# VectorE divides by the sums of a half of the heads ahead of the next phi and the next mask

## What was changed

On VectorE alone, the division of half 0 of chunk c-1 goes ahead of the slot's first phi unit and of the mask of half 0 of chunk c; the division of half 1 goes from behind the mask of half 1 to ahead of the third phi unit. No instruction is added, removed or resized, and the programs of the other engines are unchanged.

```diff
                 for c in SLOTS:
                     M = c // MC + 1
                     s4 = 4 * (c % MC)
+                    if 0 <= c - 1 < NCH:
+                        divide(c - 1, 0)
                     if M < NM:
                         phi(M, s4)
                     if 0 <= c < NCH:
                         masked(c, 0)
-                    if 0 <= c - 1 < NCH:
-                        divide(c - 1, 0)
                     if M < NM:
                         phi(M, s4 + 1)
                     if 0 <= c - 1 < NCH and not last(c - 1):
                         s_add(c - 1)
+                    if 0 <= c - 1 < NCH:
+                        divide(c - 1, 1)
                     if M < NM:
                         phi(M, s4 + 2)
                     if 0 <= c < NCH:
                         masked(c, 1)
-                    if 0 <= c - 1 < NCH:
-                        divide(c - 1, 1)
                     if M < NM:
                         phi(M, s4 + 3)
```

## What the kernel has to compute

```python
xn = _layernorm(x, axis=-1)            # x: (32, 2048, 1024)
# attention
q, k, v = xn @ Wq.T, xn @ Wk.T, xn @ Wv.T          # 16 heads of 64
phi_q = elu(q) + 1; phi_k = elu(k) + 1
# scan over the positions of a sequence
S = S + phi_k[..., :, None] * v[..., None, :]
z = z + phi_k
num = einsum('bhd,bhde->bhe', phi_q, S)
den = sum(phi_q * z, axis=-1, keepdims=True) + EPS
attn = (num / den) @ Wo.T + bo
# linear layer with weights unfolded from small factors G1, G2
out_real = x_real @ W_real.T - x_imag @ W_imag.T + bias_real
out_imag = x_real @ W_imag.T + x_imag @ W_real.T + bias_imag
y = x + attn + concatenate([out_real, out_imag])
```

## The kernel as it stood

| | |
|---|---|
| median of 2 runs | 1369.35 us (1368.39 to 1370.32) |
| profiled execution: its own time | 1368.16 us |
| span of its slowest core (core 4) | 1366.6 us |
| spans of the cores | 1362.4 to 1366.6 us |
| granted TensorE clock of the cores | 0.986 to 0.990 |
| busy: PE, DVE, ACT, POOL | 92%, 63%, 19%, 17% |
| chain that ended last: PE, DVE, issue, ACT | 72%, 14%, 7%, 3% |

### Its profile

One profiled execution on the slowest core, in us unless ns is written; L12 is line 12 of the kernel. 1 busy time (PEld: TensorE's weight loads), 2 busy tenths in 40 slices (PEclk: granted clock), 3 DMA queues, 4 the chain that ended last, 5 costly groups with the idle time before them and its releaser, 6 DMA issues.

```text
span 1366.6 us, 26583 instructions; the slowest of 8 cores (1362.4 to 1366.6 us)
## 1 busy us (share of the span) xinstructions
PE 1256.4 (92%) x9088; PEld 587.1 (43%) x9088; DVE 865.8 (63%) x1501; ACT 260.2 (19%) x513; POOL 237.8 (17%) x180
## 2 busy tenths in 40 slices
PE   0468999999999999999999999999999999999987
PEld 0123444444444444444444444444444444444433
DVE  2487666676666667666766666676666666655533
ACT  0122121122122222211222122122212122211100
POOL 7700111111020101101110111111011101111112
PEclk9989999999999999999999999999999999999999
DMA  9993555445545544644554445445445544432333
GB/s 192 193 160 86 125 132 126 110 115 136 107 114 131 133 110 108 136 112 115 125 136 110 113 130 134 107 111 135 110 112 132 134 109 83 98 90 78 78 95 107
DMA packets 262514, 162.85 MB, mean 119 GB/s; under 512 B 220912, under 2 KB 237296, under 8 KB 262384
## 3 DMA queue, kind: packets, MB, share of 16 engines
q1 hardware_dynamic: 245744, 152.76, 46.3%
q0 software_dynamic: 16640, 8.39, 5.2%
HBM read 85.56 MB, written 33.55 MB: 87 GB/s over the span
## 4 chain that ended last, share of the span: by engine, by line
PE 72%; DVE 14%; issue 7%; ACT 3%; DMA 2%; DVEq 1%; SPq 1%; ACTq 0%
PE bG L305 24%; PE bG L334 16%; PE bG L338 16%; PE bG L318 9%; DVE sc_sb L514 5%; DVE att_tok L530 3%; ACT esc L453 2%; DMA xn_fm<-xn_pre 2%; PE bN L407 2%; PE bN L375 2%; DVE esc L505 2%; PE bS L363 1%; PE bN L351 1%; DVE rec_t L526 1%; DVE x_res L564 1%
## 5 line engine op out<-in xcount | busy, mean ns | idle before, releaser
L305 PE MATMUL bG<-xn_fm,wt_Wk 128*128 128x512 bf16 x1024 | 244.5, 383 | 48.5 <-DMA xn_fm<-xn_pre 48.5
L505 DVE TENSOR_SCALAR esc<-esc 128x512 bf16<-128x512 bf16 x256 | 139.3, 544 | 221.1 <-ACT esc L453 221.1
L453 ACT ACTIVATE esc<-bG 128x512 bf16<-128x512 f32 x256 | 152.5, 597 | 652.3 <-PE bG L305 652.3
L305 PE MATMUL bG<-xn_fm,wt_Wq 128*128 128x512 bf16 x1024 | 244.9, 383 | 13.8 <-DVE phi_q L507 8.2
L318 PE MATMUL bG<-wt_Wv,xn_fm 128*128 128x512 bf16 x1024 | 247.0, 385 | 0.0
L334 PE MATMUL bG<-m_sb,xn_fm 128*128 128x512 bf16 x1024 | 243.5, 381 | 0.0
L338 PE MATMUL bG<-wt_Wo,att_fm 128*128 128x512 bf16 x1024 | 241.9, 379 | 0.0
L210 POOL CAST s_bf<-s_f 128x520 bf16<-128x520 f32 x60 | 37.2, 620 | 1093.3 <-DVE s_f L546 934.2
L552 DVE TENSOR_TENSOR x_res<-bG,x_res 128x512 f32<-128x512 f32 x128 | 88.6, 692 | 139.6 <-PE bG L338 139.0
L305 PEld LDWEIGHTS bG<-xn_fm,wt_Wk 128*128 128x128 bf16 x1024 | 94.5, 98 | 152.5 <-issue 52.7
L514 DVE TENSOR_TENSOR sc_sb<-bS,mask 128x1024 bf16<-128x1024 f32 x128 | 155.6, 1215 | 6.9 <-PE bN L375 6.4
(11 more groups left out here) (36 smaller groups left out, 556.5 us busy)
## 6 DMA issues: line engine op xcount, KB each, us to landing
x_ln<-x SPq DMA_DIRECT2D x64, 512.0 KB, 6.2
x_res<-x SPq DMA_DIRECT2D x64, 512.0 KB, 7.1
y<-x_res SPq DMA_DIRECT2D x64, 512.0 KB, 3.0
pk_tok<-phi_k SPq DMA_TRANSPOSE x512, 2.4
wt_Wk<-Wk POOLq DMA_DIRECT2D x4, 512.0 KB, 27.9
wt_Wq<-Wq POOLq DMA_DIRECT2D x4, 512.0 KB, 47.4
wt_Wv<-Wv POOLq DMA_DIRECT2D x4, 512.0 KB, 59.9
wt_Wo<-Wo POOLq DMA_DIRECT2D x4, 512.0 KB, 74.3
```

What stands on the lines that cost most here:

```text
L305: mm = pe.matmul(bG[g][:, :], wt[w][:, kc, 128 * i:128 * (i + 1)], xn_fm[M % 3][:, kc, :], start=(kc == 0), stop=(kc == 7))
L453: act.activation(esc[t % 4][:, :], bG[bank["qk", M, u]][:, :], AF.Exp).then_inc(act_exp, 1)
L505: dve.tensor_scalar(e[:, :], e[:, :], 1.0, None, ALU.min).then_inc(dve_min, 1)
```

## On the chip

Faster: a run takes 2.8% less time than it did.

The changed kernel takes 1331.09 us (median) against 1369.94 us for the kernel before: ratio 0.9723, 95% interval 0.971 to 0.9735. That is 2.8% faster; 1347 us had been forecast, with 1339 to 1358 as the range. The profiled execution took 1331.56 us, the span of its slowest core (core 1) is 1330.0 us.

The account below looks back on a forecast made before the run. TensorE was taken to set the time, nearly without a gap except ahead of the state update. 1369.4 - 23.5 (gap closed) + 1.5 (next wait) gave about 1347 us, range 1339 to 1358.

Parts of the forecast that it names:

- 22 us net: Whole kernel: 23.5 us won from the gap ahead of the state update, less 1.5 us for the next wait.
- The first and last slots: TensorE's waits at the start and end: some of the 32.1 us in 57 waits, set aside without a price.
- The gap of a middle slot: TensorE ahead of the state update: waits 0.42 us for VectorE's division of half 0; closing it 56 times wins 23.5 us.
- The new wait: Half 1 on TensorE, waiting for the state addition: level or some hundredths late in each slot, 1.5 us in all.
- two microseconds ahead of need: VectorE's division of half 0, put first: ends near 611.3, two microseconds before the state update wants it.
- the state addition stayed out of the way: VectorE's state addition in steady slots: again ends near 615.2, releasing half 1 at about 615.56, against 615.55 wanted.
- the second half of the slot was off TensorE's path: Division of half 1 falls into GpSimd's long addition; VectorE gains slack, but nothing of it is on TensorE's path.

## Review

### Why the prediction was wrong

The kernel became 38 us faster (1369.9 to 1331.1 us), where 22 us net had been forecast. The main cause is that VectorE's division of half 0, which TensorE needs before it may overwrite the sums with the state update, no longer stands behind a phi unit and the mask: with this one move alone the kernel took 1329.1 us (ratio 0.9716), with the move of half 1 alone 1369.3 us (ratio 1.0002). The forecast named this mechanism and missed how much it pays, in three terms (a slot is one turn of the loop, and in a middle slot every kind of work is present):

- **The first and last slots: 11.9 us left out, 10.2 of them in the last.** The forecast set the waits of the start and the end aside "where VectorE is loaded otherwise" and gave them no price. This is the step that failed most. In the waits view of the kernel before, six such waits alone made 9.5 of the 32.1 us (0.6 and 2.2 at the start; 1.2, 1.2, 1.4 and 2.9 at the end). In the last four slots with scores TensorE has no matmuls for phi units between the sums and the state update, so the wait was 1.2 us or more in place of 0.42, and the mean granted clock of the three slots looked at was 0.90, against 1.00 after the change. Such a slot went from some 16.7 us to 13.9: about 1.1 us from the wait, as slots with both gaps in which the clock did not fall took 15.0, and about 1.7 from the lower clock (eight large matmuls in 3.21 us instead of 1.73, and the small ones ahead of them). The Trainium skill, "TensorE: Matmul & The Clock Gate", section "What's actually happening", says that the array's clock has two levels, 1.2 and 2.4 GHz, chosen by how busy the engine has been of late. The trace agrees: in these slots the clock was down behind two gaps of 1.2 us, and with the first of them gone it stayed at 1.00. With the order mask, division, phi the kernel took 1336.2 us: middle slots as fast as after the change, last slots with their waits and, in two of three, their clock of 0.90 back. In the first three slots, which took 1.7 us less (50.9 to 49.2), two waits for the division, of 0.6 and 2.2 us, are gone and one of 1.3 us for the state addition is new; these slots differ between the cores by up to 3 us, so the size is less certain.
- **The gap of a middle slot: 0.49 us, not 0.42.** The waits view gives 0.42 us for the slot shown, and it counts from the modelled end of the matmuls ahead of it. From start to start the state update came 2.31 us behind the projection of v before and 1.82 us after, and the slot went from 19.84 to 19.36 us. The 53 slots with an update gave 26.2 us, where 56 times 0.42, or 23.5 us, had been taken.
- **The new wait: nothing in the middle slots, not 1.5 us.** The forecast carried over the 0.36 us from the end of the division to the state update as the time that the state addition would need to release half 1. In the last slots, where that release is really waited for, it took 0.25 us (addition over at 1284.51, half 1 begun at 1284.76). In a middle slot the addition ended 0.42 us before half 1 began, so 0.17 us were to spare and no wait arose.

The sum with the measured terms is 26.2 + 10.2 + 1.7 us, or 38.1 us, which is the 22.0 of the forecast and 11.9 + 2.7 + 1.5 from the three terms. The spans of the two profiles differ by 36.6 us, since the first slot began 0.5 us later after the change and the work behind the last scores took 1.0 us longer; the medians of all runs differ by 38.9 us.

What held: the division ended two microseconds ahead of need (1.94), the state addition stayed out of the way in the middle slots, and the second half of the slot was off TensorE's path. There the move of half 1 put the division under GpSimd's long addition instead of the bf16 minimum: with this move alone VectorE's busy time fell by 64 us (865.8 to 801.6) and the kernel's time not at all. The Trainium skill, "SBUF — State Buffer", section "SBUF: two separate sides", says that VectorE's faster modes and GpSimd share a port pair as an exclusive lock, held for a whole instruction. The trace agrees: with half 0 moved alone a minimum that takes 0.28 us elsewhere began 0.63 us into GpSimd's addition of 2.35 us and ended 0.15 us after it.

The phi unit and the mask, which both stood ahead of the division of half 0, are two obstacles of different weight. With the division behind phi and ahead of the mask, 1329.1 us, all is won; behind the mask and ahead of phi, 1336.2 us, only the middle slots are, since passing either one alone frees more time than their gap of 0.49 us.

### What to carry to other kernels

When a wait sits in a repeated slot, price it in each kind of slot on its own: filling, steady, draining. Here the slots with fewer independent units had the same wait three times as long or longer, and a lower clock of TensorE followed it. Take the size of a gap from start to start between kernels or slots with and without it, and put first on the helping engine what the busiest engine waits for; work saved on the helping engine elsewhere, here 64 us, bought nothing.

### What the runs showed of the hardware

The clock of TensorE fell behind two short gaps of 1.2 us each with only the 0.44 us of the state update between them (L318 3.38 us in place of 1.89), in a stretch whose mean granted clock was 0.90, while slots with one gap of 1.20 us kept 1.00. With both gaps present it fell in most such slots and not in all: in 19 of 24 on the eight cores of the kernel before, and in 14 of 24 with the mask ahead of the division. A slot in which it fell took about 1.7 us longer than one in which it did not (16.7 against 15.0). A bf16 minimum of 128x512 on VectorE took 0.28 us alone, and 1.47 and 1.87 us in the slots shown in which GpSimd's addition began ahead of it.
